# Output projection moved three steps forward, two norm chains instead of three, four scaled buffers, earlier route sums

## Chip, cores and metric

The kernel runs on one NeuronCore of a Trainium2 chip. The metric is the device time of one execution in microseconds. Engines: PE (TensorE: matrix products and transposes), DVE (VectorE), ACT (ScalarE), POOL (GpSimd), SP (its queue issues most DMAs).

## Reference

One transformer layer over x of shape (4, 1024, 512), float32, cut to what matters here:

```python
x = x + attention(layernorm(x))      # 16 heads of 128, causal
x = x + moe(layernorm(x))            # 64 experts, top 8 of 4 groups, and a shared MLP

# attention
q = rope(rmsnorm(x @ wq));  latent = x @ w_kv_down
k = rmsnorm(concat(rope(latent @ w_k_rope), latent @ w_k_nope));  v = latent @ wv
out = softmax(causal(q @ k.T / sqrt(128))) @ v;   y = out @ wo
# route: sigmoid(x @ router.T), best 4 of 8 groups, best 8 experts,
# weights = score / sum(score) * 2.5, a slot in the expert's buffer for each choice
```

## The kernel before

Four parts follow one another: preparing split weights, the attention pipeline (`pipeline`), the routing and shared MLP of the last batch (`route_last`), and the experts. The change lies in `pipeline`.

**Groups and steps.** The pipeline goes through 4 batches of 8 head pairs: 32 groups, counted 0 to 31 here. A group G holds 2 heads of 1024 queries, that is 16 tiles of 128 queries, one for each of its 16 steps (`STEPS`). Each engine has its own instruction list for a step and runs it in order; engines meet at semaphores alone. A float32 product is three fp32r products of split high and low parts (`mm3`), so most values are written twice: the high part by ACT, the low part by DVE or POOL.

**In step n** PE computes the scores of tile n+2 (`score_tile`), then small tasks that are placed in steps by tables (`values_at`, `rows_at`, `project_at`, `turn_at`), then turns the probabilities of tile n (`turn_probs`). DVE begins the step with the row maximum of tile n+2 (`row_max`) and ends it with the low part of the turned probabilities (`low_probs`), which the next step's `turn_probs` waits for.

**Tasks.** `values(u)` multiplies probabilities of query pair u (0 to 7 in a group: 4 pairs of each head) with the latent; it is placed in step 2u+3, u = 7 in step 1 of the next group. Its result is taken out by four instructions: ACT `spread_rinv` writes the buffer `scaled[u % 2]`, DVE `scale_values` multiplies into it, ACT `high_values` and POOL `low_values` split it into `attnT`. `spread_rinv(u)` waits until POOL has finished `low_values(u-2)`, since there are two such buffers. `rows(t)` is the output projection of query tile t of the group before, in steps 0 to 7; it reads `attnT` of both heads (so it waits for `low_values(4 + t // 2)`), and DVE `add_rows` adds it to `acc`. `project` makes q and k of the next group (steps 5 to 12), `turn` transposes them. POOL rotates them (`rotate`, for two tiles), makes the reciprocal roots by Newton's method (`newton_qk`: 13 instructions that each wait for the one before) from a seed that DVE writes (`rms`), and multiplies (`norm_qk`). That is done in three parts: `PARTS = [(0, 4), (4, 6), (6, 8)]`.

**Banks.** All these tasks share two PSUM banks (`psX`) in turn. A task waits until the task two before it has been taken out of its bank. `bank_table` numbers them.

**Routing.** From batch 1 on each group also routes 128 tokens of the batch before (`kind.route`): DVE `row_front`, POOL `newton_row`, PE transpose and logits, 18 levels of choice on DVE, `slots` on PE, `slot_rows` on DVE, `products` on POOL, `sums` and `entries` on DVE, and, in the next group, eight indirect DMAs on POOL (`scatter`). `Plan` gives their steps.

**Kinds of group.** 0 to 6 and 7: batch 0, no routing. 8, 16, 24: first of a batch ("fresh"). 15, 23 (and 7): last of a batch with another behind it ("over"; they also normalise and turn the next batch's x). 9 to 14, 17 to 22, 25 to 30: 18 middle groups with routing. 31 is the last; behind it `values(7)` and all eight `rows` of group 31 run alone.

Of the kernel before, what the change touches and what calls it, by code (L numbers as in the profile page):

```python
# [25 lines left out]
P = 128  # L26
# [350 lines left out]
def pipeline(nc, a, sem, sb, st, mm3, m):  # L377
# [36 lines left out]
    scaled = [sb(st, f"scaled{i}", [P, 2 * P]) for i in range(2)]  # L414
# [32 lines left out]
    prod_score = sb(st, "prod_score", [P, TOPK, EXPERTS])  # L447
# [25 lines left out]
    PARTS = [(0, 4), (4, 6), (6, 8)]  # L473
# [19 lines left out]
    def rows_at(kind, n):  # L493
        return n if n < TILES and not kind.first else None
# [16 lines left out]
    def rms_at(kind, n):  # L511
        if kind.last:
            return None
        return {10: 0, 11: 1, 13: 2}.get(n) if kind.over else {9: 0, 11: 1, 13: 2}.get(n)

    def rotate_at(kind, n):

        if kind.last:
            return None
        return {9: 0, 10: 1, 11: 2, 13: 3}.get(n) if kind.over else {7: 0, 9: 1, 11: 2, 13: 3}.get(n)  # L520
# [11 lines left out]
    SCATTER_AT = {3: [0], 4: [1], 5: [2], 6: [3], 7: [4], 8: [5], 9: [6], 10: [7]}  # L532

    def bank_table(kind):

        tasks = []
        for n in range(STEPS):
            v, r, q, t = values_at(kind, n), rows_at(kind, n), lat_at(kind, n), turn_at(kind, n)
            tasks += [("values", v[1])] if v else []
            tasks += [("rows", r)] if r is not None else []  # L540
# [8 lines left out]
        last = tasks.index(("values", 2 * PAIRS - 2))  # L549
        return {task: (i - last) % 2 for i, task in enumerate(tasks)}  # L550
# [4 lines left out]
    AFTER_VALUES = 1  # L555
# [10 lines left out]
    def _(sp):  # L566
# [21 lines left out]
        def body(b, g, G, kind):  # L588
# [49 lines left out]
    def _(pool):  # L638
# [51 lines left out]
        def norm_qk(G, i):  # L690
            newton_qk(G, i)
            pool.wait_ge(S["rope_done"], 2 * PAIRS * G + PARTS[i][1])
            pool.wait_ge(S["rn_made"], NP * G + i + 1)
            for t in range(*PARTS[i]):
                r = rn[:, t, :].unsqueeze(2).to_broadcast([P, 2 * PAIR, DK])
                nc.gpsimd.tensor_tensor(qk[:, t], qk[:, t], r, ALU.mult).then_inc(S["qk_normed"], 1)  # L696

        def low_values(G, u):
# [3 lines left out]
            nc.gpsimd.tensor_tensor(attnT[:, 1, h, at], scaled[u % 2][:], attnT[:, 0, h, at].bitcast(F32),  # L702
# [8 lines left out]
        def products(R):  # L711

            hold(pool, S["r_onehot"], R + 1)
            nc.gpsimd.tensor_tensor(prod_row, onehot, row[:].unsqueeze(1).to_broadcast([P, TOPK, EXPERTS]),
                                    ALU.mult).then_inc(S["r_prods"], 1)
            nc.gpsimd.tensor_tensor(prod_score[:], onehot, score[:].unsqueeze(1).to_broadcast([P, TOPK, EXPERTS]),
                                    ALU.mult).then_inc(S["r_prods"], 1)

        def body(b, g, G, kind):
            R = G - GROUPS  # L720
            for n in range(STEPS):
# [15 lines left out]
                if rms_at(kind, n) is not None:  # L737
                    norm_qk(G + 1, rms_at(kind, n))
# [3 lines left out]
        for i in range(NP):  # L742
            for pair in range(PARTS[i][0] // 2, PARTS[i][1] // 2):
                rotate(0, pair, opening=pair == 0)
            norm_qk(0, i)
# [6 lines left out]
    def _(act):  # L752
# [27 lines left out]
        def spread_rinv(G, u, bank, opening=False):  # L780
            act.wait_ge(S["valued"], 2 * PAIRS * G + u + 1)
            if not (opening and u < 2):
                act.wait_ge(S["attn_low"], 2 * PAIRS * G + u - 1)
            nc.scalar.activation(scaled[u % 2][:], bank[:, 2 * P:4 * P], ACT.Copy).then_inc(S["rinv_spread"], 1)  # L784

        def high_values(G, u):
            h, pair = u // PAIRS, u % PAIRS
            act.wait_ge(S["attn_scaled"], 2 * PAIRS * G + u + 1)
            nc.scalar.activation(attnT[:, 0, h, 2 * pair * P:(2 * pair + 2) * P], scaled[u % 2][:],  # L789
# [81 lines left out]
        spread_rinv(G, 2 * PAIRS - 1, psX[AFTER_VALUES])  # L871
# [3 lines left out]
    def _(dve):  # L875
# [77 lines left out]
        def scale_values(G, u, bank):  # L953
            dve.wait_ge(S["rinv_spread"], 2 * PAIRS * G + u + 1)
            nc.vector.tensor_tensor(scaled[u % 2][:], bank[:, 0:2 * P], scaled[u % 2][:], ALU.mult).then_inc(S["attn_scaled"], 1)  # L955
# [109 lines left out]
        def sums(R):  # L1065
            dve.wait_ge(S["r_prods"], 2 * R + 2)
            nc.vector.tensor_reduce(score_k[:], prod_score[:], AX.X, ALU.add).then_inc(S["r_sums"], 1)
# [18 lines left out]
        def body(b, g, G, kind):  # L1086
# [21 lines left out]
            for n in range(STEPS):  # L1108
# [8 lines left out]
                if rows_at(kind, n) is not None:  # L1117
                    add_rows(G - 1, n, bank["rows", n], 16 * b if kind.fresh else 16 * b + 16)
# [63 lines left out]
        scale_values(G, 2 * PAIRS - 1, psX[AFTER_VALUES])  # L1182
        for t in range(TILES):
            add_rows(G, t, psX[(AFTER_VALUES + 1 + t) % 2], 16 * BATCH)
            if t:
                dve.wait_ge(S["rows_added"], TILES * G + t)
                nc.vector.bn_stats(m["stats3"][:, t - 1, :], acc[:, t - 1, :]).then_inc(sem("l_stats"), 1)
        dve.wait_ge(S["rows_added"], TILES * G + TILES)
        nc.vector.bn_stats(m["stats3"][:, TILES - 1, :], acc[:, TILES - 1, :]).then_inc(sem("l_stats"), 1)

    @block.tensor
    def _(pe):
# [130 lines left out]
        def body(b, g, G, kind):  # L1323
            of = BANK_OF[kind]
            R = G - GROUPS
            last_turn = 1
            turned = {}
            free[last_turn] = (S["qkT_low"], 2 * PAIRS * G + 2)
            free[1 - last_turn] = (S["qkT_low"], 2 * PAIRS * G + 1) if kind.first else (S["attn_scaled"], 2 * PAIRS * G - 1)
            if kind.route and kind.fresh:  # L1330
                pe.wait_ge(S["rt_loaded"], 16)
            for n in range(STEPS):
# [12 lines left out]
                if rows_at(kind, n) is not None:  # L1345
                    k = of["rows", n]
                    rows(G - 1, n, psX[k], free[k])
                    free[k] = (S["rows_added"], TILES * (G - 1) + n + 1)
# [40 lines left out]
            if not kind.last:  # L1389
                assert of["values", 2 * PAIRS - 2] == 0 and of["turn", 0, 1] == last_turn  # L1390
# [17 lines left out]
        k = AFTER_VALUES  # L1408
        values(G, 2 * PAIRS - 1, psX[k], free[k])
        free[k] = (S["attn_scaled"], 2 * PAIRS * G + 2 * PAIRS)  # L1410
        for t in range(TILES):
# [875 lines left out]
```

## Time and profile before

| | us |
|---|---|
| median of 3 runs | 3578.31 |
| lowest, highest | 3574.59, 3581.86 |
| the profiled execution | 3570.29 |
| its span | 3568.5 |
| busy: PE, DVE, POOL, ACT | 3114.5, 2390.9, 1888.9, 1731.5 |
| mean granted TensorE clock | 0.952 of full speed |

A group begins here where DVE starts `row_max` of tile 2. PE is busy 87% of the span. A busy share is a mean over stages with different limits: in the pipeline PE is the fullest engine, behind it come DMAs of the experts. A row of the timeline gives the start, the length, the engine, the line, and in brackets how long the engine stood idle before it and what ended that.

### The profile page before, as it was taken

What the parts mean: (1) busy time and instruction counts of PE and PEld (TensorE: products, weight loads), DVE (VectorE), ACT (ScalarE), POOL (GpSimd) and SP (SyncE); (2) the same over time, 40 slices, a digit from 0 to 9 for tenths busy, and PEclk for the clock granted to TensorE, in tenths of its full rate; (3) what the DMA queues carried; (4) which work ended last, traced back from release to release, by engine and by line L of the source; (5) the groups of instructions that cost most, each with busy time, mean ns of one, the idle gap of its engine ahead of it and who ended that gap; (6) DMA issues with size and microseconds to landing.
All of it is one profiled execution on the core that took longest, in us unless ns stands there. A gap on an engine that the chain in (4) does not pass through costs nothing. (4 is left out here: it accounts for less than half of the span.)

```text
span 3568.5 us, 71782 instructions
## 1 busy us (share of the span) xinstructions
PE 3114.5 (87%) x20864; PEld 2688.2 (75%) x20864; DVE 2390.9 (67%) x5362; ACT 1731.5 (49%) x4075; POOL 1888.9 (53%) x3685
## 2 busy tenths in 40 slices
PE   3489999998999988888999889898998876999997
PEld 1378888887888887787888778888887645778776
DVE  2366666766777776676777766777777526777775
ACT  2255565555555554554555445555554333555553
POOL 0153454445555554555555545555554364777775
PEclk7689999999999999999999999999999987999999
DMA  8410110112111110311111112111112547999997
GB/s 282 155 41 27 38 41 26 50 49 77 46 47 39 49 67 22 105 40 39 39 42 45 63 45 81 39 53 38 38 38 93 174 59 192 239 237 241 238 235 160
DMA packets 186382, 323.86 MB, mean 91 GB/s; under 512 B 27360, under 2 KB 105056, under 8 KB 176848
## 3 DMA queue, kind: packets, MB, share of 16 engines
q1 hardware_dynamic: 130096, 227.18, 18.7%
q0 software_dynamic: 41344, 75.72, 11.5%
q10 hardware_dynamic: 14752, 18.88, 1.5%
q8 instruction: 64, 1.05, 0.1%
q14 instruction: 126, 1.03, 0.1%
HBM read 227.28 MB, written 94.51 MB: 90 GB/s over the span
## 5 line engine op out<-in xcount | busy, mean ns | idle before, releaser
L702 POOL TENSOR_TENSOR attnT<-scaled,attnT 128x256 fp32r<-128x256 f32 x256 | 186.4, 733 | 722.8 <-ACT attnT L789 722.4
L963 DVE TENSOR_TENSOR pT<-bank,pT 128x512 fp32r<-128x512 f32 (+3 forms) x768 | 400.3, 548 | 49.3 <-ACT pT L802 46.2
L945 DVE TENSOR_REDUCE nmax<-psS 128x1 f32<-128x128 f32 (+7 forms) x512 | 382.8, 748 | 25.8 <-issue 20.9
L1272 PE MATMUL bank<-ident,probs 128*128 128x128 f32 x2304 | 348.7, 279 | 57.4 <-DVE pT L963 56.5
L776 ACT ACTIVATE probs<-psS,nmax 128x128 f32<-128x128 f32 (+7 forms) x512 | 387.8, 757 | 12.2 <-DVE nmax L945 11.7
L802 ACT ACTIVATE pT<-bank 128x512 fp32r<-128x512 f32 (+3 forms) x768 | 353.1, 501 | 73.5 <-PE bank L1272 70.6
L97 PE MATMUL bank<-pT,lat 128*128 128x256 f32 (+1 forms) x1280 | 368.4, 288 | 0.0
L98 PE MATMUL bank<-pT,lat 128*128 128x256 f32 (+1 forms) x1280 | 361.0, 282 | 0.0
L99 PE MATMUL bank<-pT,lat 128*128 128x256 f32 (+1 forms) x1280 | 359.9, 281 | 0.0
L757 ACT ACTIVATE sq<-bank 128x512 f32<-128x512 f32 x256 | 153.0, 598 | 393.8 <-PE bank L99 393.8
L784 ACT ACTIVATE scaled<-bank 128x256 f32<-128x256 f32 x256 | 98.4, 384 | 479.0 <-POOL attnT L702 257.2
L1272 PEld LDWEIGHTS bank<-ident,probs 128*128 128x128 f32 x2304 | 265.4, 142 | 77.8 <-DVE pT L963 57.4
L97 PE MATMUL psS<-kT,qT 128*128 128x512 f32 (+3 forms) x768 | 308.1, 401 | 16.1 <-DVE kT L939 9.9
L97 PE MATMUL bank<-wqk,xnT 128*128 128x256 f32 x1024 | 303.2, 296 | 19.9 <-DVE kT L939 16.8
L915 DVE TENSOR_REDUCE ss<-sq 128x4 f32<-128x512 f32 x256 | 174.9, 683 | 197.9 <-ACT sq L757 192.4
L97 PE MATMUL bank<-wvo,attnT 128*128 128x512 f32 x512 | 226.9, 443 | 83.8 <-DVE scaled L955 59.4
L99 PE MATMUL bank<-wqk,xnT 128*128 128x256 f32 x1024 | 289.6, 283 | 0.0
L98 PE MATMUL bank<-wqk,xnT 128*128 128x256 f32 x1024 | 289.1, 282 | 0.0
L99 PE MATMUL psS<-kT,qT 128*128 128x512 f32 (+3 forms) x768 | 271.2, 353 | 0.0
L98 PE MATMUL psS<-kT,qT 128*128 128x512 f32 (+3 forms) x768 | 270.4, 352 | 0.0
L696 POOL TENSOR_TENSOR qk<-qk,rn 128x512 f32<-128x512 f32 x256 | 259.7, 1041 | 14.2
L98 PEld LDWEIGHTS bank<-pT,lat 128*128 128x128 f32 x1280 | 245.5, 192 | 0.0
(356 smaller groups left out, 9832.9 us busy)
## 6 DMA issues: line engine op xcount, KB each, us to landing
wqk<-wqk_split SPq DMA_DIRECT2D x32, 1280.0 KB, 5.5
wvo<-wvo_split SPq DMA_DIRECT2D x32, 1024.0 KB, 4.9
gu_raw<-in_w_gate SPq DMA_DIRECT2D x64, 352.0 KB, 4.7
gu_raw<-in_w_up SPq DMA_DIRECT2D x64, 352.0 KB, 6.5
dn_raw<-in_w_down SPq DMA_DIRECT2D x64, 256.0 KB, 3.8
xT_rows<-xrT SPq DMA_DIRECT2D x24, 512.0 KB, 2.6
xs<-xT_rows SPq DMA_DIRECT2D x6, 2048.0 KB, 10.3
wqk_split<-part ACTq DMA_DIRECT2D x10, 1024.0 KB, 7.7
```

Of the source, the lines that this page charges most:

```text
L97: nc.tensor.matmul(dst, lh, rh, start=start, stop=False)
L98: nc.tensor.matmul(dst, lh, rl, start=False, stop=False)
L99: return nc.tensor.matmul(dst, ll, rh, start=False, stop=stop)
L696: nc.gpsimd.tensor_tensor(qk[:, t], qk[:, t], r, ALU.mult).then_inc(S["qk_normed"], 1)
L702: nc.gpsimd.tensor_tensor(attnT[:, 1, h, at], scaled[u % 2][:], attnT[:, 0, h, at].bitcast(F32), ALU.subtract).then_inc(S["attn_low"], 1)
L757: nc.scalar.activation(sq[:].rearrange("p s n -> p (s n)"), bank[:], ACT.Square).then_inc(S["squared"], 1)
L776: nc.scalar.activation(probs[n % 4][:, 0:(t + 1) * P], psS[:, n % 2, 0:(t + 1) * P], ACT.Exp, bias=nmax[:, n % 4:n % 4 + 1], scale=1.0, ac ...
L802: nc.scalar.activation(pT[u % 2][:, 0, 4 * c:4 * c + k, (n % 2) * P:(n % 2 + 1) * P], psT[c][:, 0:k * P].rearrange("p (j q) -> p j q", q=P ...
L915: nc.vector.tensor_reduce(ss[:, t, :], sq[:], AX.X, ALU.add).then_inc(S["sq_summed"], 1)
L945: nc.vector.tensor_reduce(nmax[:, n % 4:n % 4 + 1], psS[:, n % 2, 0:(t + 1) * P], AX.X, ALU.max, negate=True).then_inc(S["max_made"], 1)
L963: nc.vector.tensor_tensor(pT[u % 2][:, 1][at], psT[c][:, 0:k * P].rearrange("p (j q) -> p j q", q=P), pT[u % 2][:, 0][at].bitcast(F32), AL ...
L1272: last = nc.tensor.transpose(psT[c][:, (j - 4 * c) * P:(j - 4 * c + 1) * P], probs[n % 4][:, j * P:(j + 1) * P], ident[:])
```

## The change

- `rows(t)` for t = 0, 1, 2 runs in steps 13, 14, 15 of its own group, the other five in steps 0 to 4 of the next group. Behind the last group five are left.
- `scaled` has four buffers: `spread_rinv(u)` waits for `low_values(u-4)`.
- `PARTS = [(0, 4), (4, 8)]`: two seeds and two Newton chains for a group. Seeds in steps 8 and 12 (9 and 12 in "over"), chains in 9 and 13 (10 and 13), `norm_qk` two tiles at a time in steps 9, 10, 14, 15 (10, 11, 14, 15).
- In routing groups but the fresh ones: slot, products, sums, entries in steps 9, 10, 12, 13 instead of 10, 11, 14, 15. The eight scatters go to steps 0 to 8 instead of 3 to 10.
- `prod_score` lies in `xr`, so POOL's products wait until `xr` has been stored and turned, and SP loads the next row only after the first sum (`r_sums`).
- Bank numbers follow the new order of tasks.

```diff
-    scaled = [sb(st, f"scaled{i}", [P, 2 * P]) for i in range(2)]
+    scaled = [sb(st, f"scaled{i}", [P, 2 * P]) for i in range(4)]
...
-    prod_score = sb(st, "prod_score", [P, TOPK, EXPERTS])
+    prod_score = xr[:].rearrange("p (k n) -> p k n", n=EXPERTS)
...
-    PARTS = [(0, 4), (4, 6), (6, 8)]
+    ROWS_EARLY = 3
+    PARTS = [(0, 4), (4, 8)]
...
     def rows_at(kind, n):
-        return n if n < TILES and not kind.first else None
+
+        if n >= STEPS - ROWS_EARLY:
+            return 0, n - STEPS + ROWS_EARLY
+        return (1, n + ROWS_EARLY) if n + ROWS_EARLY < TILES and not kind.first else None
...
-        return {10: 0, 11: 1, 13: 2}.get(n) if kind.over else {9: 0, 11: 1, 13: 2}.get(n)
+        return {9: 0, 12: 1}.get(n) if kind.over else {8: 0, 12: 1}.get(n)
...
+    def newton_at(kind, n):
+        if kind.last:
+            return None
+        return {10: 0, 13: 1}.get(n) if kind.over else {9: 0, 13: 1}.get(n)
+
+    def norm_at(kind, n):
+        if kind.last:
+            return []
+        return {10: [0, 1], 11: [2, 3], 14: [4, 5], 15: [6, 7]}.get(n, []) if kind.over else {9: [0, 1], 10: [2, 3], 14: [4, 5], 15: [6, 7]}.get(n, [])
...
-        return Plan(3, 5, 6, 8, 9, 12, 13, 14, 15) if kind.fresh else Plan(0, 2, 3, 5, 6, 10, 11, 14, 15)
+        return Plan(3, 5, 6, 8, 9, 12, 13, 14, 15) if kind.fresh else Plan(0, 2, 3, 5, 6, 9, 10, 12, 13)
...
-    SCATTER_AT = {3: [0], 4: [1], 5: [2], 6: [3], 7: [4], 8: [5], 9: [6], 10: [7]}
+    SCATTER_AT = {0: [0], 2: [1], 3: [2, 3], 4: [4], 5: [5], 6: [6], 8: [7]}
...
+            if kind.route:
+                hold(sp, S["r_sums"], 5 * (G - GROUPS) + 1)
             if kind.route and not kind.over and not kind.last:
                 load_row(b, g + 1, 3)
...
             hold(pool, S["r_onehot"], R + 1)
+            hold(pool, S["xr_out"], 16 * (R + 1))
+            hold(pool, S["r_turned"], R + 1)
...
-            if not (opening and u < 2):
-                act.wait_ge(S["attn_low"], 2 * PAIRS * G + u - 1)
+            if not (opening and u < 4):
+                act.wait_ge(S["attn_low"], 2 * PAIRS * G + u - 3)
```

## Rows read from the trace of the kernel before

**Rows 1.** Windows: length, busy by engine, granted clock, DMA; whole pipeline, then groups.

```profile
186.60:2746.80 2560.20, 2313.79 (x16333) 2071.76 (x16333) 1813.34 (x4373) 1335.77 (x3386) 1342.72 (x3113) 0.98 0.14 48
...
254.18:681.83 427.65, 409.88 (x2978) 373.24 (x2977) 280.48 (x584) 243.68 (x624) 191.12 (x468) 1.00 0.11 38
...
774.85:860.90 86.05, 74.38 (x531) 66.84 (x530) 57.23 (x150) 42.97 (x108) 47.41 (x111) 0.96 0.28 93
860.90:1343.81 482.91, 440.34 (x3097) 393.09 (x3096) 354.71 (x878) 250.80 (x640) 269.50 (x604) 0.97 0.13 47
1343.81:1446.77 102.96, 82.27 (x563) 71.66 (x562) 73.05 (x189) 47.17 (x114) 52.32 (x134) 0.98 0.09 32
...
2746.76:2760.36 13.60, 11.13 (x51) 8.91 (x50) 10.90 (x19) 0.99 (x3) 0.73 (x1) 1.00 0.00 0
```

**Rows 2.** Timeline of PE in middle group 11, its idle times.

```profile
1075.70 0.20 PE L1318 MATMUL bank<-chosen,before 128*128 128x64 bf16 x1 [0.74 <-ACT qk L760]
...
1090.04 0.98 PE L1272 MATMUL bank<-ident,probs 128*128 128x128 f32 x7 [0.58 <-DVE pT L963]
...
1094.52 1.12 PE L1272 MATMUL bank<-ident,probs 128*128 128x128 f32 x8 [0.78 <-DVE pT L963]
...
1099.38 0.50 PE L97 MATMUL bank<-wvo,attnT 128*128 128x512 f32 x1 [2.96 <-DVE scaled L955]
...
1104.67 0.43 PE L1283 MATMUL bank<-ident,rinv 128*128 128x128 f32 x2 [0.86 <-DVE acc L969]
```

**Rows 3.** Timelines of DVE and ACT, group 11: behind the wait of 2.96.

```profile
1098.90 0.42 DVE L955 TENSOR_TENSOR scaled<-bank,scaled 128x256 f32<-128x256 f32 x1 [3.64 <-ACT scaled L784]
...
1098.48 0.38 ACT L784 ACTIVATE scaled<-bank 128x256 f32<-128x256 f32 x1 [5.88 <-POOL attnT L702]
```

**Rows 4.** Timeline of POOL, group 11: the first instruction of each piece.

```profile
1074.36 0.22 POOL L649 TENSOR_TENSOR newt<-newt,newton 128x16 f32<-128x16 f32 x1 [4.86 <-DVE rn L930]
...
1079.74 4.04 POOL L696 TENSOR_TENSOR qk<-qk,rn 128x512 f32<-128x512 f32 x4
...
1085.64 1.31 POOL L714 TENSOR_TENSOR onehots<-onehots,row 128x512 f32<-128x512 f32 x1
...
1088.14 0.87 POOL L685 TENSOR_TENSOR prod<-qk,rope 128x128 f32<-128x128 f32 x2
...
1090.74 0.19 POOL L649 TENSOR_TENSOR newt<-newt,newton 128x8 f32<-128x8 f32 x1
...
1097.67 0.72 POOL L702 TENSOR_TENSOR attnT<-scaled,attnT 128x256 fp32r<-128x256 f32 x1
```

**Rows 5.** Waits in the whole pipeline: us in total, times, longest.

```profile
ACT scaled L784 <- POOL attnT L702: 257.2, 54, 6.5
```

**Rows 6.** Windows of group 11: steps 0 to 5, 6 to 9, 10 to 15.

```profile
1022.93:1051.68 28.75, 27.02 (x180) 23.64 (x180) 19.92 (x41) 13.49 (x35) 11.48 (x28) 1.00 0.08 28
1051.68:1074.23 22.55, 21.63 (x170) 20.33 (x170) 17.95 (x57) 11.48 (x31) 10.62 (x18) 1.00 0.17 59
1074.23:1103.46 29.23, 24.17 (x169) 20.92 (x167) 21.35 (x53) 17.03 (x43) 23.05 (x56) 0.95 0.13 45
```

**Rows 7.** Timeline of DVE, group 11: step 9 begins, one-hot, an addition.

```profile
1069.97 0.68 DVE L945 TENSOR_REDUCE nmax<-psS 128x1 f32<-128x512 f32 x1
...
1078.41 0.70 DVE L1062 TENSOR_TENSOR onehots<-number,expert 128x512 f32<-128x512 f32 x1
...
1103.93 0.68 DVE L969 TENSOR_TENSOR acc<-bank,acc 128x512 f32<-128x512 f32 x1
```

**Rows 8.** Timelines of PE and DVE in fresh group 16, step 14.

```profile
1529.79 1.54 PE L1272 MATMUL bank<-ident,probs 128*128 128x128 f32 x6 [6.49 <-DVE pT L963]
...
1526.69 0.69 DVE L1067 TENSOR_REDUCE score_k<-prod_score 128x8 f32<-128x512 f32 x1 [5.80 <-POOL prod_score L716]
```

**Rows 9.** Timeline of PE at the end of "over" group 15.

```profile
1444.10 0.68 PE L97 MATMUL psS<-kT,qT 128*128 128x384 f32 x1 [5.37 <-DVE kT L939]
```

**Rows 10.** DMA issues of the page: KB each, us to landing.

```profile
wqk<-wqk_split SPq DMA_DIRECT2D x32, 1280.0 KB, 5.5
```

More of the change, by code:

```diff
@@ L539, in bank_table @@
             tasks += [("values", v[1])] if v else []
-            tasks += [("rows", r)] if r is not None else []
+            tasks += [("rows", r[1])] if r is not None else []
             tasks += [("lat_turn", lat_turn_at(kind, n), part) for part in range(2)] if lat_turn_at(kind, n) is not None else []
@@ L548, in bank_table @@
             tasks += [("slot",)] if kind.route and n == plan(kind).slot else []
-        last = tasks.index(("values", 2 * PAIRS - 2))
-        return {task: (i - last) % 2 for i, task in enumerate(tasks)}
+        return {task: (i - len(tasks)) % 2 for i, task in enumerate(tasks)}
     kinds = [Kind(r, f, fr, o, l) for r in (False, True) for f in (False, True) for fr in (False, True)
@@ L736, in body @@
                     rotate(G + 1, rotate_at(kind, n))
-                if rms_at(kind, n) is not None:
-                    norm_qk(G + 1, rms_at(kind, n))
+                if newton_at(kind, n) is not None:
+                    newton_qk(G + 1, newton_at(kind, n))
+                for t in norm_at(kind, n):
+                    norm_qk(G + 1, t)
         for q in range(2):
@@ L744, in _ @@
                 rotate(0, pair, opening=pair == 0)
-            norm_qk(0, i)
+            newton_qk(0, i)
+            for t in range(*PARTS[i]):
+                norm_qk(0, t)
         batches(pool, body)
@@ L870, in _ @@
         high_values(G, 2 * PAIRS - 2)
-        spread_rinv(G, 2 * PAIRS - 1, psX[AFTER_VALUES])
+        spread_rinv(G, 2 * PAIRS - 1, psX[TAIL_BANK])
         high_values(G, 2 * PAIRS - 1)
@@ L1117, in body @@
                 if rows_at(kind, n) is not None:
-                    add_rows(G - 1, n, bank["rows", n], 16 * b if kind.fresh else 16 * b + 16)
+                    back, t = rows_at(kind, n)
+                    add_rows(G - back, t, bank["rows", t], 16 * b if kind.fresh and back else 16 * b + 16)
                 between(n, 1)
@@ L1388, in body @@
                 turn_probs(G, n, kind.first)
-            if not kind.last:
-                assert of["values", 2 * PAIRS - 2] == 0 and of["turn", 0, 1] == last_turn
+            if kind.over:
+                assert of["rows", ROWS_EARLY - 1] == 0 and of["turn", 0, 1] == 1
+            else:
+                assert of["values", 2 * PAIRS - 2] == 0 and of["rows", ROWS_EARLY - 1] == 1
         for t in range(TILES):
@@ L1407, in _ @@
         G = BATCH * GROUPS - 1
-        k = AFTER_VALUES
+        k = TAIL_BANK
         values(G, 2 * PAIRS - 1, psX[k], free[k])
         free[k] = (S["attn_scaled"], 2 * PAIRS * G + 2 * PAIRS)
-        for t in range(TILES):
-            k = (AFTER_VALUES + 1 + t) % 2
+        for t in range(ROWS_EARLY, TILES):
+            k = (TAIL_BANK + 1 + t - ROWS_EARLY) % 2
             rows(G, t, psX[k], free[k])
```

60 lines of the change are left out of this document (32 added, 28 removed).

## The prediction

> **What bounds the kernel now.** I read the busy time by engine in windows first, for the pipeline as a whole and then for its kinds of group. In the 2560.2 us of the pipeline PE is busy for 2313.8, DVE for 1813.3 and POOL for 1342.7, so PE is the bound and everything it can still give back is its idle time, 246.4 us, and what it loses at a lower clock: the granted share is 0.98, so about 51 us [rows 1]. The six groups without routing (1 to 6) take 427.65 us with 17.8 idle and the full clock. The six middle groups 9 to 14 take 482.91, that is 80.5 each, with 42.6 idle, 7.1 each, and a share of 0.97, worth 2.4 each; there are three such sets [rows 1].
>
> Then the timeline of PE in one middle group, for where its idle time lies: 2.96 us before the first `rows` of the next group, 0.86 before the next `values`, 0.74 in step 10, and 0.58 and 0.78 in steps 13 and 14 [rows 2]. Then backwards along the longest. PE waits for DVE's `scale_values`, DVE stood 3.64 us for ACT's `spread_rinv`, ACT stood 5.88 us for POOL's `low_values` [rows 3]. ACT waits there because two `scaled` buffers tie it to the `low_values` two pairs back. Over the pipeline that wait comes 54 times, 257.2 us [rows 5]. POOL is late because it works without a break from 1074.36 to 1097.67: a Newton chain, four norms, products, a rotation, a second chain, two norms, all in front of that `low_values` [rows 4]. So PE's largest idle time is a queue on POOL, passed on through a buffer, and POOL is not full: in that group it is busy for 23.05 of the last 29.23 us and for 22.1 of the 51.3 before [rows 6].
>
> **The change part by part.**
>
> *Four buffers.* `spread_rinv` now waits for a `low_values` two pairs (four steps) earlier. POOL's lag, about 6 us at its worst here (the 5.88), is less than four steps (the last six steps take 29.23, so four about 19) [rows 3, 6]. The 2.96 and the 0.86 behind it go. The price is two more tiles in SBUF, no instruction.
>
> *Clock.* In the last part of the middle group the granted share is 0.95, in its first two parts 1.00, and in groups 1 to 6 it is 1.00 over 427 us [rows 1, 6]. The fall from 2.4 towards 1.2 GHz comes with the 2.96 us of idle PE. If that goes, 2.4 us for each middle group go with it. The Trainium skill speaks against this: "TensorE: Matmul & The Clock Gate", section "A second HAM failure mode: psum-queue depth-cycling", says that many short pauses between groups of matmuls, from going round PSUM banks, can make the clock fall and rise too. By that rule the share would stay as it is and the sum would be smaller by the clock's 2.4 us a group. I go by the row: groups 1 to 6 go round the same two banks with 3.0 us idle each and keep the full clock [rows 1].
>
> *Projection earlier.* A `rows` task is 1.39 us of PE (eight in 11.13) [rows 1] and one addition of 0.68 on DVE [rows 7]. Three of them move from steps 5 to 7 to steps 13 to 15. In the middle group PE is then busy in steps 10 to 15 for 24.17 less 1.5 (the clock) plus 4.2 = 26.9 us, and DVE for 21.35 + 2.0 = 23.4 less what leaves (the slot rows, of which the one-hot of 0.70 is the largest, and one seed): about 21.5 [rows 6, 7]. PE stays the fuller one by 5 us, and the waits of 0.58 and 0.78 for DVE's `low_probs` are covered by the added matmuls. In steps 6 to 9 PE falls to 21.63 - 2.8 = 18.8 and DVE to 17.95 - 1.4 + 1.5 (slot rows come to step 9, an estimate: the 0.70 and four small ones) + 0.5 (a seed) = 18.5 [rows 6, 7]. There they are level, and since DVE works in order I keep 1.5 us of new idle PE time for it (bounds 0 and 4).
>
> *The new wait.* `rows(2)` in step 15 needs `low_values(5)`, which POOL does in step 14, behind chain and rotation of step 13. Pieces by starts: a chain of 16 values 5.4 (1074.36 to 1079.74), two norms 2.0, products 2.5, rotation 2.6, `low_values` 0.7 [rows 4]. From the first chain to the end of `low_values(5)` that is chain 5.4, norms 2.0, low 0.7, products 2.5, norms 2.0, rotation 2.6, low 0.7, rotation 2.6, chain 5.4, low 0.7 = 24.6 us. Its seed now comes a step earlier, at the end of DVE's step 8 (1069.97) plus about 0.5: 1095.1 [rows 7]. PE ended `values(6)`, the task in front, at 1094.52 - 0.78 = 1093.74; without the 0.74 and 0.58, and with `rows(0)` and `rows(1)` added (2.8), that is 1095.2 [rows 2]. The two are level: I take 0.5 us of wait (bounds 0 and 3.8, the latter if the chain starts no sooner than today's 1074.36 [rows 4]). Queued behind a waiting PE are `turn_probs(15)` and all scores, so such a wait counts in full. `rows(0)` needs `low_values(4)` at 16.2 of the 24.6 us, 1086.7; PE gets there about 1087, also level; it shares the 0.5.
>
> *Two chains.* One chain of eight values less for a group: from 1090.74 to 1097.67 less two norms, 4.9 us of POOL [rows 4]. It lies beside PE, so it is worth nothing by itself; it is what lets POOL reach `low_values(5)` in time. DVE saves three small seed instructions.
>
> *Route and queues.* Products, sums and entries move within DVE and POOL. The scatters go to steps 0 to 8, where POOL is busy for 11.48 + 10.62 of 51.3 us [rows 6]: hidden, and if not, `newton_row` and the row's normalising come later by a scatter or two. SP now holds the next row's load until DVE's step 12, and behind it stands the load of `wqk`, which lands in 5.5 us [rows 10] and is used in step 5 of the next group; the row is used in step 0. Between lie three or more steps, over 10 us [rows 6]. I cost both at 0; if the cover fails it is one landing, 5.5, a group.
>
> **The sum**, against the profiled 3570.3 (8.0 below the median of 3578.3; I add them at the end).
> - Groups 1 to 6: 17.8 idle, 3 left: -15 [rows 1].
> - 18 middle groups: 7.1 idle + 2.4 clock - 2.8 left (1.5 DVE, 0.5 new wait, 0.8 for the 0.74 and the like) = 6.7 each: -121 [rows 1, 2].
> - Three fresh groups: 11.7 idle and 0.96 [rows 1]. The largest wait, 6.49, is DVE's `sums` waiting 5.80 for POOL's products behind the second chain [rows 8]. That chain is now behind the products, so it goes; but `low_values(5)` then comes late for `rows(2)`: products, rotation, chain and low are 11.2 us behind a one-hot that stays in step 12, against under two steps of PE (26.9 us over six steps, 4.5 each), about 8, so 3 come back (bounds 0 and 6). With part of the clock: -7 each, -21.
> - "Over" groups 7, 15, 23: 5.37 of the 20.7 idle in group 15 is the transposed k of the next group, whose ACT copy stands behind the same `spread_rinv` [rows 1, 9]; most of the rest is DVE's work in steps 2 to 7, which loses three additions. -4.5 each, -13.
> - Group 0 takes three `rows` more (4.2) with little idle time to fill, the end has three fewer (4.2, of which DVE's three statistics keep some): +1.
>
> -169, so 3401 for the profiled execution and **3409** for the median. Left uncertain: 18 middle groups at 0 to 9.5 each.
>
> **The rivals.**
> - *The wait on POOL takes the old one's place.* If the first chain starts no sooner than now, PE waits 3.8 us at `rows(2)` and the clock falls as today: a middle group saves 9.5 - 2.8 - 3.8 - 2.4 = 0.5, in all 9 + 15 + 13 + about 5 us: 3536. For it: the two times are level within 0.2 us. Against: the seed does move a step.
> - *The clock does not come back.* The short waits that are left (0.5 to 0.9 us, several a group) keep the share at 0.97: 18 x 2.4 less, 43: 3452. For it: the fresh groups with other waits have 0.96; against it groups 1 to 6 [rows 1]. The rule of the Trainium skill named above stands beside this one.
> - *Slower: `low_values(5)` stands behind a chain whose seed is late.* The seed of the second chain is now at the end of DVE's step 12, which also gets the sums, and the rotation and chain of step 13 stand before `low_values(5)` in POOL's order. Each us of seed beyond POOL's own time is a us of PE at `rows(2)`. It decides from 6.7 us a routing group on; at 9 us over 24 groups it is +55 on the kernel: 3633. Against: DVE has 29.23 - 21.35 = 7.9 us idle in steps 10 to 15 [rows 6].
> - *It doesn't act:* POOL's lag moves to another wait of the same length: 3578 within 7.
>
> **How the numbers follow.** Forecast 0.66, own range 3375 to 3450 (the middle groups at 4.5 to 8.5 each); wait on POOL 0.12 (half of it ends between the forecast and its price); clock 0.10; slower 0.06; no effect 0.06. The range of 8 in 10 runs from 3370, all of the middle groups' 9.5 being out of reach, to 3505, which takes in the clock and half of the new wait. About 0.2%, 7 us, is what a measurement here can tell from no change: faster 0.89, same 0.04, slower 0.07.
>
> **What would show it.** Right: the wait of ACT's `scaled` for POOL nearly gone; middle groups 73 to 75 us with PE idle under 4 and the clock at 0.99 or more; no wait of DVE's `sums` in fresh groups. Wrong: PE idle before `wvo` matmuls with POOL's `attnT` as releaser, over 2 us in each middle group (the new wait); PE waiting for `low_probs` or for turned k in steps 6 to 9 (DVE the bound); middle groups with little idle time and still 0.97 (the clock).

## The result, and the profile after

The changed kernel takes 3430.99 us in the median against 3580.09 for the kernel before on the same chip: 0.959 of its time, 95% interval 0.9566 to 0.9613. Of its four executions one took 4830.1 us at a mean granted clock of 0.575; the other three lie between 3430.28 and 3431.16. The profiled execution takes 3430.28 (span 3428.5), 140.0 less than the one of before, where the sum had -169. The forecast of 3409 is 22 too low, and the time lies in the range.

Windows of the kernel after, columns as in [rows 1]: whole pipeline; groups 1 to 6; fresh group 8; middle groups 9 to 14; over group 15; middle groups 25 to 30.

```profile
186.86:2623.50 2436.64, 2280.68 (x16387) 2065.52 (x16388) 1817.16 (x4314) 1339.53 (x3389) 1273.11 (x2704) 0.99 0.14 51
254.00:659.33 405.33, 405.33 (x2978) 371.40 (x2977) 274.38 (x567) 244.13 (x624) 179.11 (x396) 1.00 0.11 40
751.80:837.30 85.50, 75.00 (x535) 67.19 (x534) 60.12 (x148) 43.20 (x108) 42.67 (x90) 0.98 0.26 84
837.30:1277.51 440.21, 421.26 (x3086) 383.98 (x3085) 352.49 (x859) 249.79 (x636) 259.00 (x534) 1.00 0.15 52
1277.51:1382.35 104.84, 87.45 (x578) 76.73 (x577) 72.58 (x185) 47.95 (x116) 49.07 (x117) 0.95 0.12 40
...
2095.00:2549.70 454.70, 424.52 (x3078) 386.51 (x3077) 352.49 (x860) 250.19 (x636) 257.90 (x534) 0.99 0.12 43
```

Groups 1 to 6 have no idle time of PE left at all, 427.65 has become 405.33 [rows 1]. A middle group of the second and third batch takes 73.4 instead of 80.5, with 3.2 us of idle time and the full clock. But the same six groups in the last batch take 75.8 each, over group 15 has become longer (102.96 before), and fresh group 8 has lost only 0.6.

What PE still waits for in middle group 11 (timeline of PE; two `project` tasks and the slots). Of the five rows of [rows 2] four are gone; the slots still wait, 0.41 instead of 0.74.

```profile
1016.25 0.39 PE L97 MATMUL bank<-wqk,xnT 128*128 128x256 f32 x1 [1.44 <-DVE kT L959]
1027.33 0.39 PE L97 MATMUL bank<-wqk,xnT 128*128 128x256 f32 x1 [1.29 <-DVE kT L959]
1029.79 0.19 PE L1340 MATMUL bank<-chosen,before 128*128 128x64 bf16 x1 [0.41 <-DVE scaled L975]
```

From the waits: ACT's `scaled` waited for POOL 54 times, 257.2 us [rows 5]; now it waits for PE alone.

```profile
ACT scaled L804 <- PE bank L99: 322.9, 228, 4.7
```

Fresh group 8, idle times of PE, in steps 9, 10 and 15:

```profile
805.15 0.55 PE L1294 MATMUL bank<-ident,probs 128*128 128x128 f32 x3 [1.82 <-DVE pT L983]
809.22 0.39 PE L97 MATMUL bank<-wqk,xnT 128*128 128x256 f32 x1 [1.52 <-DVE kT L959]
831.68 0.66 PE L97 MATMUL bank<-wvo,attnT 128*128 128x512 f32 x1 [3.96 <-POOL attnT L716]
```

The last one is the new wait of `rows(2)` for `low_values(5)`, forecast at 3. The first two are new. Timelines of DVE and POOL at that place:

```profile
801.05 1.00 DVE L1033 TENSOR_TENSOR hi<-hi 128x16 f32<-128x16 f32 x1
801.98 0.16 DVE L1034 TENSOR_TENSOR mid<-hi 128x16 f32<-128x16 f32 x1
802.06 1.02 DVE L1035 TENSOR_TENSOR low<-lo 128x16 f32<-128x16 f32 x1
```

```profile
800.98 2.06 POOL L710 TENSOR_TENSOR qk<-qk,rn 128x512 f32<-128x512 f32 x2
```

The levels of choice are instructions of 0.16 us. Beside each `norm_qk` of POOL, about 1.03 us, one of them takes 1.00 or 1.02: it ends when POOL's instruction ends. The Trainium skill, "SBUF — State Buffer", section "Who interferes with whom", says that a DVE instruction with two inputs in SBUF shares a port with GpSimd and that the one issued first shuts the other out; the rows agree.

Last, a middle group of the last batch (26) beside one of the second (11): timeline of DVE over the jump back to the start of the loop.

```profile
2245.35 0.15 DVE L971 RECIPROCAL rinv<-rsum 128x2 f32<-128x2 f32 x1
2248.06 0.56 DVE L965 TENSOR_REDUCE nmax<-psS 128x1 f32<-128x384 f32 x1 [2.56 <-PE psS L1279]
...
1057.35 0.15 DVE L971 RECIPROCAL rinv<-rsum 128x2 f32<-128x2 f32 x1
1057.61 0.56 DVE L965 TENSOR_REDUCE nmax<-psS 128x1 f32<-128x384 f32 x1
```

In batches 1 and 2 there is no gap; in the last batch there are 2.55 to 2.85 us at every jump, five times. The releaser that the row names misleads: the first register instruction of the loop starts only at 2247.94, so it is the head of the loop that comes late.

### The profile page after: what moved, and what is told of

It reads as the page before. It is cut to its first block and busy times, and to the rows that moved or that the text cites. A ratio compares the mean times of both kernels' runs of the same rounds, so it can differ in the third digit from the quotient of the medians.

```text
span 3428.5 us, 70486 instructions
## 1 busy us (share of the span) xinstructions
PE 3070.2 (90%) x20864; PEld 2673.4 (78%) x20864; DVE 2377.8 (69%) x5266; ACT 1733.7 (51%) x4075; POOL 1811.4 (53%) x3269
## 5 line engine op out<-in xcount | busy, mean ns | idle before, releaser
L97 PE MATMUL psS<-kT,qT 128*128 128x512 f32 (+3 forms) x768 | 303.4, 395 | 7.8 <-DVE kT L959 3.8
L99 PE MATMUL psS<-kT,qT 128*128 128x512 f32 (+3 forms) x768 | 268.2, 349 | 0.0
L98 PE MATMUL psS<-kT,qT 128*128 128x512 f32 (+3 forms) x768 | 266.7, 347 | 0.0
L98 PEld LDWEIGHTS bank<-pT,lat 128*128 128x128 f32 x1280 | 246.5, 193 | 0.0
L99 PEld LDWEIGHTS bank<-pT,lat 128*128 128x128 f32 x1280 | 245.8, 192 | 0.0
```

The lines of the kernel that those rows point to most:

```text
L97: nc.tensor.matmul(dst, lh, rh, start=start, stop=False)
L98: nc.tensor.matmul(dst, lh, rl, start=False, stop=False)
L99: return nc.tensor.matmul(dst, ll, rh, start=False, stop=stop)
```

## The experiments

Theory A is the prediction's: two buffers pass POOL's queue on to PE, four cut that. Theory B: the order on POOL is the cause. Theory C came up later: POOL has to do less. All ratios are to the kernel before on the same chip.

### Buffers alone

Two routing tiles (`replaced`, `half`) share the place of `raised`, since the buffers would not fit otherwise.

```diff
-    scaled = [... for i in range(2)]
+    scaled = [... for i in range(4)]
-                act.wait_ge(S["attn_low"], 2 * PAIRS * G + u - 1)
+                act.wait_ge(S["attn_low"], 2 * PAIRS * G + u - 3)
```

> The kernel before with four scaled buffers and nothing else of the change (two small routing tiles share the place of a third, to make room). Theory A (the two buffers pass POOL's queue on to PE, as the prediction has it): the wait of ACT's scaled for POOL's attnT falls from 257 us to under 20, the 2.96 and 0.86 of PE in a middle group go and the clock there is 1.00; middle groups 80.5 -> about 74.5, the whole about 3465 (-110). Theory B (POOL's order is the cause, the lag only moves to another wait): middle groups 79 to 80, the whole 3550 to 3575, with a new PE or ACT wait behind POOL of about the old length.

Measured: 3579.3, ratio 1.001 (0.9981 to 1.0039). Its waits, the timeline of PE in group 11, and the window of groups 9 to 14:

```profile
ACT scaled L784 <- PE bank L99: 326.2, 244, 3.9
...
DVE xr L988 <- POOL rstd L658: 48.0, 18, 2.9
PE bank L97 <- POOL attnT L702: 46.8, 25, 2.2
```

```profile
1028.38 0.80 PE L97 MATMUL bank<-wvo,attnT 128*128 128x512 f32 x1 [2.54 <-DVE kT L939]
...
1093.19 0.79 PE L97 MATMUL bank<-wvo,attnT 128*128 128x512 f32 x1 [2.11 <-POOL attnT L702]
```

```profile
853.19:1338.39 485.20, 441.77 (x3084) 395.06 (x3082) 355.94 (x878) 250.45 (x637) 266.07 (x596) 0.96 0.13 47
```

The wait that I named went, all 257 us of it, and nothing was gained. `rows(0)` needs `low_values(4)`, the very instruction that the buffer waited for, and now waits for it directly, 2.11 us; another 2.54 stand in step 2. Groups 1 to 6, which have no routing, did become 5.8 us shorter; the middle and the "over" groups together became 12.0 longer. Theory A has fallen.

### Two chains alone

The kernel before with `PARTS`, `rms_at`, `newton_at`, `rotate_at` and `norm_at` of the change, two buffers.

```diff
-    PARTS = [(0, 4), (4, 6), (6, 8)]
+    PARTS = [(0, 4), (4, 8)]
...
-        return {10: 0, 11: 1, 13: 2}.get(n) if kind.over else {9: 0, 11: 1, 13: 2}.get(n)
+        return {9: 0, 12: 1}.get(n) if kind.over else {8: 0, 12: 1}.get(n)
```

> The kernel before with the new norm schedule alone (two seeds and two chains in steps 8/9 and 12/13, norms two tiles at a time in steps 9, 10, 14, 15), still two scaled buffers, rows and route where they were. Theory A: a chain less on POOL is worth little while two buffers tie ACT to it; the scaled wait stays over 150 us, the whole 3560 to 3580. Theory B: the wait came from the second chain standing in front of low_values(4) in step 12; that chain is now behind it in step 13, so the wait goes with the order alone: scaled wait under 60 us, middle groups 75 to 76, the whole 3470 to 3490.

Measured: 3461.2, ratio 0.9711 (0.965 to 0.9771). The window of groups 9 to 14, and the idle time of ACT ahead of `scaled` in the pipeline by what ended it (this is all of it):

```profile
837.43:1289.20 451.77, 426.56 (x3086) 384.67 (x3084) 346.83 (x861) 251.09 (x636) 261.65 (x541) 0.99 0.14 50
```

```profile
  PE bank L99: 333.5, 241
```

115 of the 149 us come from the part that I had costed at nothing, and the buffer's wait goes with two buffers too. The time lies 9 us below the range of theory B, and its order is not the only thing in this run: there is also a chain less, and an earlier start. The first seed is made in step 8 instead of 9, and POOL's first chain of group 11, which had stood 4.86 us for it [rows 4], stands 1.02:

```profile
1039.31 0.27 POOL L659 TENSOR_TENSOR newt<-newt,newton 128x16 f32<-128x16 f32 x1 [1.02 <-DVE rn L943]
```

It begins 47.3 us into the group instead of 51.4.

### Two buffers in the changed kernel

```diff
-    scaled = [... for i in range(4)]
+    scaled = [... for i in range(2)]
-                act.wait_ge(S["attn_low"], 2 * PAIRS * G + u - 3)
+                act.wait_ge(S["attn_low"], 2 * PAIRS * G + u - 1)
```

> The changed kernel with two scaled buffers instead of four. Theory A: ACT's wait for POOL comes back, over 150 us in all, and PE's idle time at the end of a middle group with it: middle groups 77 to 80, the whole 3500 to 3560. Theory B: low_values(4) and (5) are early enough by the new order on POOL, no wait: the whole within 10 us of 3431.

Measured: 3426.77, ratio 0.9594 (0.9559 to 0.9628); the changed kernel has 0.959. The four buffers are worth nothing here either. In the profile a middle group is 0.9 us shorter (434.90 for six, against 440.21). That lies in step 6: DVE's `lo` took 1.53 us with four buffers, beside POOL's rotation, and 0.18 with two. The number of buffers as such doesn't decide that: with two, the same instruction takes 1.51 to 1.52 in group 18 and in the last batch, and with four, in the run further below that changes fresh and "over" groups alone, it takes 0.18 in groups 9 to 14. Timelines of DVE, first with four, then with two, and the window of groups 9 to 14 with two:

```profile
1012.59 1.53 DVE L1031 TENSOR_TENSOR lo<-biased 128x32 f32<-128x32 f32 x1
```

```profile
1083.73 0.18 DVE L1031 TENSOR_TENSOR lo<-biased 128x32 f32<-128x32 f32 x1
```

```profile
837.68:1272.58 434.90, 421.24 (x3086) 384.01 (x3085) 347.52 (x860) 249.42 (x636) 258.88 (x534) 1.00 0.15 52
```

### Rows late

All else as changed; the bank numbers follow.

```diff
-    ROWS_EARLY = 3
+    ROWS_EARLY = 0
...
+        return (1, n) if n < TILES and not kind.first else None
```

> The changed kernel with all eight rows in steps 0 to 7 of the next group, as before; buffers, chains and route as changed. The prediction's step: early rows cover the waits of 0.58 and 0.78 for low_probs in steps 13 and 14 and take work out of steps 5 to 7, so without them a middle group takes 1.4 to 3 us more (75 to 76.5), groups 1 to 6 get back most of their 3 us of idle time, and the whole is 3465 to 3495. Rival: the early rows carry nothing, buffers and order do all: 3425 to 3435, and fresh groups lose their wait of rows(2) for POOL (3.5 us).

Measured: 3468.33, ratio 0.9693 (0.9667 to 0.9718). So the early rows carry 37 us, and early route sums, scatters and buffers, which this kernel has and the one with two chains alone has not, carry none on balance: in the profiles its 18 middle groups are 17.6 us longer than with two chains alone, its fresh groups 14.4 shorter. Windows of groups 1 to 6, fresh group 8, groups 9 to 14:

```profile
251.33:662.67 411.34, 405.94 (x2978) 371.44 (x2977) 274.17 (x567) 244.82 (x624) 177.47 (x396) 1.00 0.11 40
752.26:833.71 81.45, 73.86 (x536) 66.10 (x534) 60.01 (x148) 43.31 (x108) 39.10 (x82) 1.00 0.29 93
833.71:1289.49 455.78, 428.83 (x3085) 390.86 (x3084) 343.55 (x860) 250.88 (x636) 262.54 (x542) 0.98 0.15 51
```

What the early rows change, the changed kernel against this one: -1.0 us in a group without routing, -2.6 in a middle group (half of it idle time, 26.95 against 18.95 for six groups, half the clock, PE being busy for 428.83 at 0.98 against 421.26 at 1.00), but +4.0 in fresh group 8, where `rows(2)` waits 3.96. The three fresh groups together lose 11.2 by them, the three "over" groups 4.3.

### POOL's order alone, in two forms

The kernel before; the second chain behind `low_values(4)`. Then the third behind `low_values(5)` too (14 instead of 13).

```diff
-                if rms_at(kind, n) is not None:
-                    norm_qk(G + 1, rms_at(kind, n))
+                if {9 + kind.over: 0, 12: 1, 13: 2}.get(n) is not None and not kind.last:
+                    norm_qk(G + 1, {9 + kind.over: 0, 12: 1, 13: 2}[n])
```

> The kernel before with one place of POOL's order changed: the second of the three norm chains (tiles 4 and 5) runs in step 12 behind low_values(4) instead of in step 11 ahead of it, the first in over groups stays. Buffers, number of chains, rows and route as before. Theory B (low_values(4) stood behind that chain, and two things waited for it, the buffer and rows(0)): the wait of ACT's scaled for POOL falls from 257 us to under 80, middle groups 80.5 -> 75 to 77, the whole 3470 to 3510. Rival C (POOL's number of instructions counts, a chain less is what helped): 3555 to 3580, since the lag moves to low_values(5), which now has two chains in front of it.

> The kernel before, POOL's order alone: second norm chain in step 12 behind low_values(4) and third chain in step 14 behind low_values(5), instead of in 11 and 13 ahead of them. Still three chains, two buffers, same instructions. Theory B, in a second form (what counts is that no late chain stands in front of low_values(4) and low_values(5); moving one alone only passed the lag to the next): low_values(5) about 11 us after the start of step 12, ahead of the 5th buffer and of rows(2); PE's idle time at the end of a middle group goes, 80.5 -> 75 to 77, the whole 3465 to 3500. Rival C (POOL has to lose a chain, 4.9 us of 13 short instructions in a row): 3550 to 3580, the lag then in the turned k of steps 0 and 2 or in low_values(6).

Measured: 3575.97, ratio 0.9994 (0.9975 to 1.0012), and 3573.62, ratio 0.9996 (0.9982 to 1.001). Waits of the first:

```profile
ACT scaled L784 <- POOL attnT L702: 194.6, 28, 8.1
...
PEld bank L97 <- POOL attnT L702: 73.7, 24, 4.1
```

54 waits have become 28 longer ones: `low_values(5)` has two chains in front of it now. Of the second, the waits, then the timelines of PE and DVE in step 2 of group 11:

```profile
DVE xr L988 <- POOL rstd L658: 82.5, 18, 6.1
```

```profile
1022.52 0.79 PE L97 MATMUL bank<-wvo,attnT 128*128 128x512 f32 x1 [3.90 <-DVE kT L939]
...
1020.82 0.92 DVE L988 TENSOR_SCALAR xr<-xr,mv,rstd 128x512 f32<-128x512 f32 x1 [4.22 <-POOL rstd L658]
```

No one waits for `low_values` any more. But the third chain has pushed the small chain of the routed row (`newton_row`, step 1) back, DVE stands 4.22 us for its result, and behind DVE stands the transposed k that PE needs. Theory B has fallen in both forms, and both times lie in the range of rival C: each time the lag went to the next thing that POOL does.

### The same three chains, shorter

The third round of Newton's method is left out of the norms of q and k: 12 short instructions of POOL less in a group. Order and buffers as before.

```diff
-            newton_steps(v, ..., (NP * G + i) * 12, S["rn_made"])
+            newton_steps(v, ..., (NP * G + i) * 4 * (NEWTON - 1), S["rn_made"], NEWTON - 1)
```

> The kernel before with the third round of Newton's method left out of the q and k norms (9 instead of 13 instructions in each of the three chains, so the roots are less exact): 12 of POOL's short instructions less in a group, about 4.8 us, which is what the change takes out with its third chain. Order, buffers, rows and route as before. Theory C, as it now stands (POOL is a queue that runs late from step 9 of a group to step 2 of the next; moving pieces only passes the lag from the buffer to rows, to the second chain's low part, to the normalised row; only less work shortens it): middle groups 80.5 -> 74.5 to 76.5, the whole 3465 to 3495, like the run with two chains. Rival (the two chains helped by where they stand, not by what they save): 3550 to 3578.

Measured: 3542.36, ratio 0.9881 (0.983 to 0.9932). Theory C had 3465 to 3495, its rival 3550 and more: neither. POOL's lag did go, of the 257.2 us of [rows 5] 28.3 are left and `newton_row` is no longer among the long waits. The gain went to a new place. The wait that is left; the timelines of DVE, POOL and PE in steps 11 and 12 of group 11; the window of groups 9 to 14:

```profile
ACT scaled L784 <- POOL attnT L702: 28.3, 9, 4.2
```

```profile
1058.83 4.20 DVE L923 TENSOR_SCALAR newt<-ss 128x8 f32<-128x8 f32 x1
...
1059.21 1.29 POOL L714 TENSOR_TENSOR onehots<-onehots,row 128x512 f32<-128x512 f32 x1
1060.45 1.29 POOL L716 TENSOR_TENSOR prod_score<-onehots,score 128x512 f32<-128x512 f32 x1
...
1066.93 1.03 PE L1272 MATMUL bank<-ident,probs 128*128 128x128 f32 x6 [3.13 <-DVE pT L963]
```

```profile
835.73:1319.86 484.13, 439.24 (x3086) 397.53 (x3085) 381.02 (x878) 251.76 (x636) 257.56 (x540) 0.97 0.13 47
```

The seed of the second chain took 4.20 us. It began behind the start of a scatter on POOL and ended at 1063.03, when POOL's two products and a good part of a rotation were through; PE then stood 3.13 for DVE. This happened in 14 of the 18 middle groups, and these took 78.6 to 82.2 us. In the other four (12, 20, 27, 30) the seed took 0.24, and they took 78.1, 76.6, 74.8 and 75.0. The seed of group 12:

```profile
1140.16 0.24 DVE L923 TENSOR_SCALAR newt<-ss 128x8 f32<-128x8 f32 x1
```

DVE's busy time in groups 9 to 14 is 26 us more than before, 381.02 against 354.71 [rows 1]. So less work on POOL removes the lag, and the time that this is worth shows where DVE isn't held. The profile is of an execution of 3559.01 us, 17 above the median: its groups 0 to 30 took 44.0 us less than in the kernel before, what lies behind them 33.6 more, which nothing here explains. With all 18 middle groups at the mean of the four, 76.1, groups 0 to 30 would take 104 less (an estimate from these lengths); two chains alone took 108 off them. By this estimate the held seeds are enough for the difference to theory C; that is argued from these rows, and no run took them out alone.

### Choice a step earlier

```diff
+        if not kind.fresh and not kind.over:
+            return Plan(0, 2, 3, 4, 5, 9, 10, 12, 13)
```

> The changed kernel with logits in step 4 and the 18 levels of choice from step 5 on (instead of 5 and 6) in the middle groups and the last. Theory: what PE still stands for there (1.44 in step 6 and 1.29 in step 8, for DVE's kT) is DVE's small levels, which run beside POOL's rotation and take up to 1.5 us instead of 0.2; in step 5 DVE has 3 us idle and POOL nothing to do. Middle groups 73.4 -> 70.7 to 72, the whole 3385 to 3410. Rival: kT waits for the copies and sums of q and k alone, not for the levels: 3422 to 3433.

Measured: 3399.51, ratio 0.9493 (0.9456 to 0.9531), as the theory had it.

### Fresh and over groups

Of the diff the fresh part, and the route of the over groups:

```diff
+        if kind.fresh:
+            return {7: 0, 9: 1, 12: 2, 14: 3}.get(n)
...
+        if kind.fresh:
+            return {9: 0, 14: 1}.get(n)
...
+        if kind.fresh:
+            return {11: [0, 1], 12: [2, 3], 15: [4, 5, 6, 7]}.get(n, [])
...
+        if kind.over:
+            return Plan(0, 2, 3, 5, 6, 9, 14, 15, 15)
```

> The changed kernel with POOL's order changed in fresh and over groups only. Fresh: norms of the first four tiles in steps 11 and 12 instead of 9 and 10 (away from the levels of choice), third and fourth rotation in 12 and 14, second chain in 14 behind low_values(5), its norms in 15. Over: products in step 14 behind low_values(5) instead of 10, sums and entries in 15, third and fourth norm in 12 behind low_values(4). Theory: DVE's levels in a fresh group fall from 1.0 to 0.2 us, PE's 1.82 and 1.52 in steps 9 and 10 go, and so does the wait of rows(2) for POOL (3.5 to 4); fresh 85.4, 86.2, 81.5 -> about 80 each, over 104.8 -> 101 to 102.5; the whole 3408 to 3418. Rival D (it is the amount of DVE's work, not the neighbour on POOL): levels stay near 1 us, fresh within 1.5 us of now, the whole 3425 to 3433.

Measured: 3430.81, ratio 0.9614 (0.9555 to 0.9673): no gain in the whole, which lies where rival D had it. The windows of group 8 and group 15, and DVE's timeline at the first of the levels that had taken 1.00 in group 8:

```profile
754.91:833.02 78.11, 73.44 (x536) 66.11 (x534) 58.13 (x147) 42.87 (x108) 38.38 (x83) 1.00 0.27 91
1272.04:1384.18 112.14, 92.02 (x582) 79.78 (x580) 74.38 (x186) 48.98 (x119) 50.12 (x117) 0.91 0.11 35
```

```profile
804.13 0.17 DVE L1041 TENSOR_TENSOR hi<-hi 128x16 f32<-128x16 f32 x1
```

The fresh half did what the theory says, and rival D's reason is out: the levels that had been held beside `norm_qk` are back at 0.17 us (of the later ones two still take 1.01 and 0.85) and the group takes 78.1 instead of 85.5, though the group behind it takes 3.1 more. The over half did harm: 112.1 instead of 104.8, with the clock at 0.91. In the profile the three fresh groups are 18 us shorter and the three "over" groups 12 longer. What that order of POOL collides with there stays open.

### Code shifted

Four fulfilled waits on DVE in each step of the last batch's first group, 32 instructions in the built program.

```diff
+                if kind.fresh and isinstance(b, int):
+                    for i in range(4):
+                        dve.wait_ge(S["scored"], 1)
```

> The changed kernel with 32 instructions more on DVE (waits that are long fulfilled) in the first group of the last batch: they do nothing but shift the code of the loop behind them. Theory E (the gap of 2.4 to 2.7 us at each jump back in groups 25 to 30 comes from where the loop's code lies): the gap goes to about 0, as in groups 9 to 14 and 17 to 22, the last batch's middle groups go from 76.3 to about 73.8, the whole 3415 to 3421. By the page Runtime: NRT & Kernel Launch of the Trainium skill, section Instruction fetch mechanics, code comes in blocks of 256 instructions of which two are held; a loop of 279 would fit or not by where it starts. Rival F (something else in the last batch, its DMAs or its rows): gap and 3428 to 3433 stay.

Measured: 3416.15, ratio 0.9541 (0.9503 to 0.9578). DVE's timeline of group 26 over the jump, and the window of groups 25 to 30:

```profile
2243.60 0.15 DVE L971 RECIPROCAL rinv<-rsum 128x2 f32<-128x2 f32 x1
2243.87 0.56 DVE L965 TENSOR_REDUCE nmax<-psS 128x1 f32<-128x384 f32 x1
```

```profile
2097.37:2537.07 439.70, 420.23 (x3078) 383.01 (x3077) 352.26 (x861) 249.22 (x636) 257.86 (x533) 1.00 0.13 44
```

The gap is gone, and the last batch's groups take what the others take: 439.70 instead of 454.70. Where the loop's code lies was worth 15 us. The rule named in the expectation, of the Trainium skill, "Runtime: NRT & Kernel Launch", section "Instruction fetch mechanics", fits, but a single shift doesn't test its numbers.

The kernel before, and the runs above that keep its three chains, have the gap in the middle groups of batches 1 and 2 and none in the last. Timeline of DVE in the kernel before, at the start of group 12:

```profile
1103.46 0.56 DVE L945 TENSOR_REDUCE nmax<-psS 128x1 f32<-128x384 f32 x1 [1.76 <-issue]
```

Behind it stands the addition of [rows 7], and for that addition PE waits the 0.86 of [rows 2]. In the whole the gap cost the kernel before next to nothing: its six middle groups of the last batch take 482.1 us without it, against 482.9; in group 28 PE stands 1.62 in step 2 instead of 0.94 in step 0 and 0.71 in step 2 in group 11.

### All that helped, together

The diffs of the three runs above, choice early, the fresh part and the shift; once with four buffers, once with two.

> The changed kernel with three things together: choice a step earlier in middle groups and the last, POOL's order of the fresh groups (norms in 11, 12, 15, second chain behind low_values(5)), and the 32 idle instructions that shift the last loop's code; over groups as in the change. If the three add up (middle groups of the last batch 71.2 like the others, fresh 78 with the group behind it some 2 us longer): 3431 - 32 - 11 - 15 = 3373, 3365 to 3382. Rival: the last batch's gap is partly covered when its groups have other waits, or the two edits meet in the first middle group: 3383 to 3395.

> As the run with all three, with two scaled buffers instead of four. Four against two buffers cost 0.9 us in a middle group of the changed kernel, by one small DVE instruction that met POOL's rotation; with the choice moved out of the rotation's way there is nothing for either to win: within 4 us of the run with four. If two buffers win for a reason of their own: 10 us or more below it; if the lag of POOL shows again: above it.

Measured: 3365.9, ratio 0.9415 (0.9397 to 0.9433), and 3366.17, ratio 0.942 (0.9394 to 0.9446). They add up, and the buffers make no difference. Windows of group 8, 9 to 14 and 25 to 30 with four:

```profile
752.11:830.22 78.11, 73.47 (x536) 66.11 (x534) 58.16 (x147) 42.87 (x108) 38.22 (x83) 1.00 0.27 91
830.22:1259.99 429.77, 420.22 (x3085) 383.28 (x3084) 339.37 (x860) 249.13 (x636) 263.44 (x540) 1.00 0.15 53
...
2054.57:2483.43 428.86, 420.36 (x3086) 383.28 (x3085) 339.38 (x861) 249.10 (x636) 262.83 (x538) 1.00 0.13 45
```

Six middle groups have 9.6 us of idle time left, 1.6 each. This version beats both kernels, the change by 65 us.

## Why the prediction was right, and where it was wrong

| term of the sum | forecast | measured |
|---|---|---|
| groups 1 to 6 | -15 | -22.3 |
| 18 middle groups | -121 | -112.7 |
| three fresh groups | -21 | -4.3 |
| over groups 7, 15, 23 | -13 | +4.2 |
| group 0, the end, all else | +1 | -4.9 |

- **Four buffers: wrong.** They were to take away the 2.96 and the 0.86. Alone they give 1.001; without them the changed kernel is no slower. (The 0.86 was never theirs, but the loop's jump.) The step that failed is "the 2.96 and the 0.86 behind it go": I followed one waiter back to `low_values(4)` and did not ask who else waits for it, though the kernel's description says that `rows(0)` does.
- **Two chains "worth nothing by itself": wrong.** Their schedule alone carries 115 us. The chain was costed as 4.9 us beside PE. But POOL in the last steps works without a break [rows 4], and then 4.9 us less of it reach every waiter behind, down to `newton_row` of the next group. That another order does not do the same is shown by the two runs with the order alone; that the amount does is borne out by the short chains, with the held seeds as a remainder. The schedule also lets the first chain begin 4.1 us earlier in the group. No run has the earlier seed with three full chains, so how the 115 us divide between the earlier start and the smaller amount stays open.
- **Early rows: right in kind, too small.** Forecast as cover for 0.58 and 0.78; they are worth 2.6 in a middle group, 37 in all, what they cost in fresh and "over" groups taken off.
- **The new wait: right.** It was taken as 0.5 in a middle group and 3 in a fresh one. Measured: none in group 11, 3.96 in group 8. The rival with 3.8 in each group did not come. (By the pieces listed, `low_values(4)` ends at 15.9 of the 24.6 us, not at 16.2; nothing hangs on it.)
- **DVE in steps 6 to 9: right place, too small.** 1.5 of new idle time forecast; 3.1 found (1.44, 1.29, 0.41) where 0.92 stood before [rows 6], so 2.2 new, inside the bounds of 0 and 4. The reason was another than the sum of DVE's work: single levels held up by POOL. With the choice moved, and all else that helped, a middle group has 1.6 of idle time altogether.
- **Clock: the forecast right, its reason only in part.** The granted share in groups 9 to 14 is 1.00, with 3.2 us of idle time in a group. With the buffers alone, and 4.65 us in two waits, it was 0.96. But idle time alone does not set it. With late rows, groups 10 and 11 have the same three waits (1.30, 0.41, 2.10) and shares of 0.98 and 1.00; with the second chain behind, group 11 stands 9.4 us, in pieces of up to 2.29, at 1.00. The rule of the Trainium skill on short pauses ("TensorE: Matmul & The Clock Gate", section "A second HAM failure mode: psum-queue depth-cycling"), weighed in the prediction, did not show in the changed kernel's groups 9 to 14; the 0.98 with late rows does not exclude it.
- **Middle groups: 73.4 in two batches (73 to 75 forecast), 75.8 in the last**, where the code's place costs 15 us over the six groups. The rows that I had read held one sign of it, the 0.86, which I gave to the buffers: the kernel before has the gap in the other two batches, where it cost next to nothing.
- **Fresh groups: the wait of `sums` went** (15.9 us in three groups before, none now), and its time was given back: 3.96 at `rows(2)`, 1.82 and 1.52 by norms that now meet the levels of choice. With late rows the three groups take 242.0 us, 15.5 less than before, so much of the -21 was there to be had, and the early rows cost 11.2 of it.
- **Over groups: sign wrong.** With late rows the three take 297.7 us, as before, so the +4.2 comes with the early rows: `rows(0)` waits 2.45 for POOL in group 15, where I had counted only the wait for k. PE's idle time in that group still fell, from 20.7 to 17.4, but PE was busy 5.2 longer (82.27, then 87.45), in part at a lower clock (0.98, then 0.95).
- **Groups 1 to 6: more than forecast.** I left 3 us of idle time there and none is left, and PE's busy time fell by 4.6 as well (409.88, then 405.33); why it fell stays open.

That the total came out near is in part luck. Two errors met: what I gave to the buffers belonged to the chains, and the middle groups' sum did not ask which. And too much in the middle, fresh and "over" groups (42 us) stood against too little elsewhere (13).

## What to carry to other kernels

Before you cost a buffer, list everyone who waits for the late instruction itself: if a second waiter stands behind it, the buffer only changes who waits. If an engine works without a break where its results are due, reordering can hand its lag round, as two orders did here; less work in that stretch shortens it, and an earlier start is worth trying. After each move, look for small instructions that have become several times longer, and for a gap at a loop's jump that another copy of the same loop doesn't have.

## What the runs showed of the hardware

- A DVE instruction can be held for the length of one POOL instruction or of several in a row: 1.00 for a level of 0.16, 1.53 for one of 0.18, 4.20 for a seed that took 0.24 in other groups of the same run. Small shifts decide: the 1.53 is in groups 9 to 14 with four buffers and not with two, but with two it is in the last batch, and with four it is gone from groups 9 to 14 when only the fresh and "over" groups are changed.
- One loop's code, built twice, had 0.1 and 2.55 to 2.85 us at the jump back, and 32 instructions ahead of the second copy made it 0.1.
- Idle time of PE did not tell the clock by itself: 3.2 us in pieces of 0.41 to 1.44 left a middle group at 1.00, 9.4 us in pieces of up to 2.29 another, two waits of 2.54 and 2.11 went with 0.96, and the same three waits (1.30, 0.41, 2.10) with 0.98 in one group and 1.00 in the next.
